# Queries' spill and stack transfers issued by ScalarE, keys' by SyncE

### What does this kernel compute?

```python
Q = (x @ Wq.T + bq).reshape(b, s, H, hd)
K = (x @ Wk.T + bk).reshape(b, s, H, hd)
V = (x @ Wv.T + bv).reshape(b, s, H, hd)
Qt = jnp.einsum('bqhf,hfg->bqhg', Q, W_cross)
scores_cross = jnp.einsum('bqhd,bkhd->bhqk', Qt, K)
K_mixed = jnp.einsum('hfg,bkhg->bkhf', M, K)
scores_conv = jnp.einsum('bqhf,bkhf->bhqk', Q, K_mixed)
scores = (gt * scores_cross + (1.0 - gt) * scores_conv) * scale
scores = jnp.where(causal[None, None], scores, -jnp.inf)
attn = jax.nn.softmax(scores, axis=-1)
out = jnp.einsum('bhqk,bkhd->bqhd', attn, V).reshape(b, s, H * hd)
return out @ Wo.T + bo
```

### What was edited?

The three queries' spills and the two queries' stack transfers of each half are issued by ScalarE, as units in its list; SyncE keeps the keys'. Spills of keys and of queries have a semaphore each, and the stacks of either wait for their own three. row_scores waits for all four stacks as before. In ScalarE's list 0.spill_queries comes behind 1.ln_rstd.3, 0.stack_queries between 1.scaled.4 and 1.axT, and both of the second half behind 2.scaled_w1. The other units keep their order.

```diff
     n += [("PE", "ax_turn"), ("ACT", "axT"), ("PE", "k_in"), ("PE", "q_in"), ("ACT", "k_high"), ("DVE", "k_split"), ("SP", "spill_keys"),
-          ("ACT", "q_high"), ("DVE", "q_split"), ("SP", "spill_queries"), ("PE", "v_in"), ("ACT", "v_ext"), ("SP", "restack")]
+          ("ACT", "q_high"), ("DVE", "q_split"), ("ACT", "spill_queries"), ("PE", "v_in"), ("ACT", "v_ext"), ("SP", "stack_keys"), ("ACT", "stack_queries")]
...
-        0.ln_rstd.3 1.fxT 0.ln_rstd.4 0.scaled.4 1.fg_tanh.0 1.fg_tanh.2 0.axT 1.fg_tanh.1 0.k_high 0.q_high 1.ln_rstd.3 1.ln_rstd.4 1.scaled.4 1.axT
-        1.k_high 1.q_high 2.scaled_w1 1.v_ext 0.max_cols 0.v_ext 0.exps.1.0 0.exps.0.1 0.exps.0.0 0.exps.1.1 0.exps.2.0 0.o_cols.1 0.exps.2.1
+        0.ln_rstd.3 1.fxT 0.ln_rstd.4 0.scaled.4 1.fg_tanh.0 1.fg_tanh.2 0.axT 1.fg_tanh.1 0.k_high 0.q_high 1.ln_rstd.3 0.spill_queries 1.ln_rstd.4
+        1.scaled.4 0.stack_queries 1.axT 1.k_high 1.q_high 2.scaled_w1 1.spill_queries 1.stack_queries 1.v_ext 0.max_cols 0.v_ext 0.exps.1.0
...
-        2.fetch.11 2.fetch.10 2.bias_rows 0.spill_keys 0.spill_queries 0.restack 1.spill_keys 1.spill_queries 1.restack 0.max_spill 0.max_stack
-        1.max_spill 1.max_stack 0.v_moved.0.0 0.v_moved.0.1 1.v_moved.0.0 1.v_moved.0.1 0.v_moved.1.0 0.v_moved.1.1 1.v_moved.1.0 1.v_moved.1.1
+        2.fetch.11 2.fetch.10 2.bias_rows 0.spill_keys 0.stack_keys 1.spill_keys 1.stack_keys 0.max_spill 0.max_stack 1.max_spill 1.max_stack
...
+        def spill(eng, t, src, which, signal):
+
+            part = blocks(A(src, 2).bitcast(BF16), HALF)
+            for c, (a, n) in which.items():
+                to = own(split_scratch)[t, :, c:c + abs(n), :]
+                of = part[:, a:a + n, :] if n > 0 else part[:, a:a + 1, :].to_broadcast([P, -n, HALF])
+                eng.dma_start(to, of).then_inc(signal, 16)
+
+        def stack(eng, t, e, to, signal):
+
+            eng.dma_start(to[e * 64:e * 64 + STACK, :, tokens()],
+                          own(split_scratch)[t].rearrange("(e a f) c n -> e (f c) a n", e=2, a=PAIRS)[e]).then_inc(signal, 16)
 
...
+                def spill_queries():
+
+                    act.wait_ge(*at("q_split"))
+                    spill(eng, 0, QPARTS, {0: (0, -3), 3: (1, -2), 5: (2, 1)}, dma_sem("queries_spilled"))
+
+                def stack_queries():
+
+                    act.wait_ge(*landed("queries_spilled", 3))
+                    for e in range(2):
+                        stack(eng, 0, e, query_stack[:, :, e, :], dma_sem("stacked"))
+
...
-                def spill(name, t, src, which):
-
-                    sp.wait_ge(*at(name + "_split"))
-                    part = blocks(A(src, 2).bitcast(BF16), HALF)
-                    for c, (a, n) in which.items():
-                        to = own(split_scratch)[t, :, c:c + abs(n), :]
-                        of = part[:, a:a + n, :] if n > 0 else part[:, a:a + 1, :].to_broadcast([P, -n, HALF])
-                        eng.dma_start(to, of).then_inc(dma_sem("spilled"), 16)
-
                 def spill_keys():
-                    spill("k", 1, KPARTS, {0: (0, 3), 3: (0, 2), 5: (0, 1)})
-
-                def spill_queries():
-                    spill("q", 0, QPARTS, {0: (0, -3), 3: (1, -2), 5: (2, 1)})
-
-                def restack():
-
-                    sp.wait_ge(*landed("spilled", 6))
-                    for t in (1, 0):
-                        for e in range(2):
-                            stack = query_stack[:, :, e, :] if t == 0 else key_stack
-                            eng.dma_start(stack[e * 64:e * 64 + STACK, :, tokens()],
-                                          own(split_scratch)[t].rearrange("(e a f) c n -> e (f c) a n", e=2, a=PAIRS)[e]).then_inc(dma_sem("stacked"), 16)
+
+                    sp.wait_ge(*at("k_split"))
+                    spill(eng, 1, KPARTS, {0: (0, 3), 3: (0, 2), 5: (0, 1)}, dma_sem("keys_spilled"))
+
+                def stack_keys():
+
+                    sp.wait_ge(*landed("keys_spilled", 3))
+                    for e in range(2):
+                        stack(eng, 1, e, key_stack, dma_sem("stacked"))
 
```

More of the change, by code:

```diff
@@ L238 @@
         2.mixed 0.ln_rstd.2 0.scaled.2 1.h_tanh 1.u_tanh 0.fxT 0.fg_tanh.2 0.fg_tanh.0 0.fg_tanh.1 1.ln_rstd.1 2.centred 1.ln_rstd.2 1.scaled.2
-        0.ln_rstd.3 1.fxT 0.ln_rstd.4 0.scaled.4 1.fg_tanh.0 1.fg_tanh.2 0.axT 1.fg_tanh.1 0.k_high 0.q_high 1.ln_rstd.3 1.ln_rstd.4 1.scaled.4 1.axT
-        1.k_high 1.q_high 2.scaled_w1 1.v_ext 0.max_cols 0.v_ext 0.exps.1.0 0.exps.0.1 0.exps.0.0 0.exps.1.1 0.exps.2.0 0.o_cols.1 0.exps.2.1
-        1.max_cols 0.o_cols.0 0.exps.3.0 0.exps.3.1 0.o_cols.2 0.o_cols.3 1.exps.0.2 0.aoT 1.exps.0.0 0.ln_rstd.5 1.exps.0.1 0.ln_rstd.6 1.exps.0.3
@@ L242 @@
[L242 to L253, removed]
@@ L254 @@
-        1.var_rstd.1 1.gelu.1.2 1.gelu.1.0 1.gelu.1.1 0.ln_rstd.7 1.ln_rstd.7
+        0.ln_rstd.3 1.fxT 0.ln_rstd.4 0.scaled.4 1.fg_tanh.0 1.fg_tanh.2 0.axT 1.fg_tanh.1 0.k_high 0.q_high 1.ln_rstd.3 0.spill_queries 1.ln_rstd.4
+        1.scaled.4 0.stack_queries 1.axT 1.k_high 1.q_high 2.scaled_w1 1.spill_queries 1.stack_queries 1.v_ext 0.max_cols 0.v_ext 0.exps.1.0
+        0.exps.0.1 0.exps.0.0 0.exps.1.1 0.exps.2.0 0.o_cols.1 0.exps.2.1 1.max_cols 0.o_cols.0 0.exps.3.0 0.exps.3.1 0.o_cols.2 0.o_cols.3 1.exps.0.2
@@ new lines @@
+        0.aoT 1.exps.0.0 0.ln_rstd.5 1.exps.0.1 0.ln_rstd.6 1.exps.0.3 0.scaled.6 1.exps.1.0 0.shift_a.0 1.o_cols.0 1.exps.1.2 0.qk_sq.0.0.0
+        1.exps.1.1 0.qk_sq.0.0.1 1.exps.2.0 0.qk_sq.0.1.1 1.exps.1.3 0.inv_norm.0.0 1.exps.2.1 0.qk_sq.0.1.0 1.o_cols.1 1.exps.2.2 1.exps.2.3
+        1.exps.3.0 1.exps.3.1 1.o_cols.2 1.exps.3.2 1.exps.3.3 0.inv_norm.0.1 1.o_cols.3 0.lkT.0.0 0.lqT.0.0 1.aoT 0.lqT.0.1 1.ln_rstd.5 0.lkT.0.1
+        1.ln_rstd.6 1.scaled.6 0.l_exp.0.0.0 1.shift_a.0 0.lv.0.0 0.l_exp.0.0.1 1.qk_sq.0.0.0 1.qk_sq.0.0.1 0.lpT_a.0.0 0.lpT_b.0.0 0.l_exp.0.1.1
@@ new lines @@
+        0.l_exp.0.1.0 0.lv.0.1 1.qk_sq.0.1.0 1.inv_norm.0.0 1.qk_sq.0.1.1 0.lpT_a.0.1 0.lpT_b.0.1 1.lv.0.1 1.lv.0.0 1.lkT.0.0 0.loT.0.0 1.lqT.0.0
+        1.inv_norm.0.1 0.loT.0.1 1.l_exp.0.0.0 1.lkT.0.1 0.shift2_a.0 1.lqT.0.1 0.centred_sq.0 1.l_exp.0.0.1 1.lpT_a.0.0 1.lpT_b.0.0 0.var_ln.0
+        0.var_rstd.0 1.l_exp.0.1.0 1.l_exp.0.1.1 0.gelu.0.1 1.lpT_b.0.1 1.lpT_a.0.1 0.gelu.0.0 1.loT.0.0 0.gelu.0.2 1.loT.0.1 0.shift_a.1
+        0.qk_sq.1.0.0 1.shift2_a.0 0.qk_sq.1.0.1 1.centred_sq.0 1.var_ln.0 0.lv.1.0 1.var_rstd.0 0.qk_sq.1.1.1 0.qk_sq.1.1.0 0.inv_norm.1.0 1.gelu.0.2
@@ new lines @@
+        1.gelu.0.1 1.gelu.0.0 0.lqT.1.0 0.lkT.1.0 0.lv.1.1 0.inv_norm.1.1 1.shift_a.1 1.qk_sq.1.0.1 0.l_exp.1.0.0 1.qk_sq.1.0.0 0.lkT.1.1 0.lqT.1.1
+        0.l_exp.1.0.1 1.lv.1.0 1.qk_sq.1.1.1 1.inv_norm.1.0 0.lpT_b.1.0 0.lpT_a.1.0 1.qk_sq.1.1.0 0.l_exp.1.1.1 0.l_exp.1.1.0 1.lkT.1.0 1.lqT.1.0
+        0.lpT_a.1.1 0.lpT_b.1.1 1.inv_norm.1.1 1.lv.1.1 0.loT.1.0 1.l_exp.1.0.1 1.l_exp.1.0.0 1.lqT.1.1 1.lkT.1.1 1.lpT_b.1.0 0.loT.1.1 1.lpT_a.1.0
+        1.l_exp.1.1.0 1.l_exp.1.1.1 0.shift2_a.1 1.lpT_a.1.1 1.lpT_b.1.1 0.centred_sq.1 1.loT.1.0 0.var_ln.1 0.var_rstd.1 1.loT.1.1 0.gelu.1.0
@@ L255 @@
+        1.shift2_a.1 0.gelu.1.2 0.gelu.1.1 1.centred_sq.1 1.var_ln.1 1.var_rstd.1 1.gelu.1.2 1.gelu.1.0 1.gelu.1.1 0.ln_rstd.7 1.ln_rstd.7
     """,
@@ L263 @@
         0.load 1.load 2.fetch.0 2.fetch.2 2.fetch.3 2.fetch.1 2.fetch.8 2.fetch.5 2.fetch.4 2.fetch.6 2.fetch.7 2.fetch.12 2.fetch.9 2.fetch.13
-        2.fetch.11 2.fetch.10 2.bias_rows 0.spill_keys 0.spill_queries 0.restack 1.spill_keys 1.spill_queries 1.restack 0.max_spill 0.max_stack
-        1.max_spill 1.max_stack 0.v_moved.0.0 0.v_moved.0.1 1.v_moved.0.0 1.v_moved.0.1 0.v_moved.1.0 0.v_moved.1.1 1.v_moved.1.0 1.v_moved.1.1
-        0.store 1.store
+        2.fetch.11 2.fetch.10 2.bias_rows 0.spill_keys 0.stack_keys 1.spill_keys 1.stack_keys 0.max_spill 0.max_stack 1.max_spill 1.max_stack
+        0.v_moved.0.0 0.v_moved.0.1 1.v_moved.0.0 1.v_moved.0.1 0.v_moved.1.0 0.v_moved.1.1 1.v_moved.1.0 1.v_moved.1.1 0.store 1.store
     """,
@@ L1675, in _ @@
                     decay, gate_tanh, centred, mixed, scaled_w1, scaled, xrT, sp_abs, sp_exp, sp_ln, sp_inv, bc_high, bc_mid, b_rows, da, last, q_cols, k_cols, mx_tanh, z_tanh, r_tanh, u_tanh, v_tanh, h_tanh, fg_tanh, score_exp,
-                    probsT, fxT, axT, k_high, q_high, v_ext, max_cols, exps, o_cols, aoT, shift_a, shift2_a, qk_sq, lv, lqT, lkT, l_exp, lpT_a, lpT_b, loT,
+                    probsT, fxT, axT, k_high, q_high, v_ext, max_cols, spill_queries, stack_queries, exps, o_cols, aoT, shift_a, shift2_a, qk_sq, lv, lqT, lkT, l_exp, lpT_a, lpT_b, loT,
                     centred_sq, var_ln, var_rstd, gelu, ln_rstd, inv_norm)}})
@@ L1919, in store @@
                     eng.dma_start(out_v[half[0]], blocks(A(OUT))).then_inc(dma_sem("stored"), 16)
-                run("SP", {f.__name__: f for f in (fetch, bias_rows, load, spill_keys, spill_queries, restack, max_spill, max_stack, v_moved, store)})
```

(1 more changed line is left out.)

### What does the profiler show before the change?

One profiled execution on the slowest core, in us unless ns is written; L12 is line 12 of the kernel. 1 busy time (PEld: TensorE's weight loads), 2 busy tenths in 40 slices (PEclk: granted clock), 3 DMA queues, 4 the chain that ended last, 5 costly groups with the idle time before them and its releaser, 6 DMA issues.

```text
span 261.2 us, 4817 instructions; the slowest of 8 cores (256.3 to 261.2 us)
## 1 busy us (share of the span) xinstructions
PE 209.2 (80%) x1796; PEld 147.7 (57%) x1796; DVE 164.5 (63%) x362; ACT 173.3 (66%) x438; POOL 87.0 (33%) x109
## 2 busy tenths in 40 slices
PE   0653979986786734878978999999999989999982
PEld 0431847865665523735545456558777565788761
DVE  2789999965262524969940473477425988834454
ACT  2597975645856953003358898898692987986790
POOL 9657897894000000000000066038100484830000
PEclk9985599999977995879999999999999999999996
DMA  6996000000000059610000000005000010110001
GB/s 130 255 362 235 1 4 0 0 0 3 0 1 0 1 162 202 106 20 5 0 10 0 3 0 3 0 24 118 8 3 0 20 43 0 43 45 3 0 0 41
DMA packets 9831, 12.08 MB, mean 46 GB/s; under 512 B 1025, under 2 KB 8266, under 8 KB 9674
## 3 DMA queue, kind: packets, MB, share of 16 engines
q1 hardware_dynamic: 9808, 11.78, 17.4%
HBM read 8.02 MB, written 1.88 MB: 38 GB/s over the span
## 4 chain that ended last, share of the span: by engine, by line
PE 47%; DVE 21%; ACT 16%; DMA 7%; issue 5%; SPq 2%; POOL 0%; DVEq 0%; POOLq 0%
PE psum L558 9%; PE psum L877 6%; DVE neg_max L1243 5%; DVE area L1151 4%; PE psum L881 3%; PE psum L972 3%; PE psum L843 3%; ACT L1370 2%; PE psum L947 2%; PE psum L660 2%; PE psum L826 2%; PE psum L934 2%; DMA query_stack<-split_scratch 2%; DMA wts<-in_wts 2%; PE psum L913 2%
## 5 line engine op out<-in xcount | busy, mean ns | idle before, releaser
L558 PE MATMUL psum<-cst,area 128*128 128x128 f32 x198 | 30.3, 283 | 8.9 <-ACT area L1433 5.8
L558 PEld LDWEIGHTS psum<-cst,area 128*128 128x128 f32 x198 | 22.5, 144 | 17.0 <-ACT area L1433 6.5
L1577 ACT ACTIVATE area<-psum 128x1024 f32<-128x1024 f32 (+1 forms) x24 | 20.8, 879 | 14.2 <-PE psum L784 11.2
L1793 POOL TENSOR_TENSOR x_res<-x_res,mv 128x256 f32<-128x256 f32 x2 | 1.2, 612 | 82.5 <-ACT y_res L1433 82.5
L1243 DVE TENSOR_REDUCE neg_max<-psum 128x2 f32<-128x1024 f32 (+3 forms) x22 | 23.3, 1122 | 5.9 <-PE psum L784 5.7
L1828 POOL TENSOR_TENSOR area<-area 128x512 f32<-128x512 f32 x8 | 10.2, 1274 | 46.2 <-DVE area L1291 46.2
L1818 POOL TENSOR_TENSOR area<-area 128x512 f32<-128x512 f32 x16 | 20.3, 1286 | 8.3 <-DVE area L1151 4.0
L801 PE MATMUL psum<-key_stack,query_stack 128*128 128x128 bf16 (+3 forms) x64 | 16.4, 354 | 7.2 <-issue 3.6
L1370 ACT ACT_TABLE_LOAD x15 | 19.2, 1283 | 1.0 <-PEq L2026 0.7
L1634 ACT ACTIVATE area<-psum,lmax 128x128 f32<-128x128 f32 x64 | 17.7, 386 | 2.9 <-DVE lmax L1303 2.9
L784 PE MATMUL psum<-bcst 128*128 128x128 bf16 x128 | 18.7, 237 | 0.0
(11 more groups left out here) (258 smaller groups left out, 557.4 us busy)
## 6 DMA issues: line engine op xcount, KB each, us to landing
wts<-in_wts SPq DMA_DIRECT2D x1, 3114.0 KB, 19.0
l_vals_moved<-l_vals SPq DMA_DIRECT2D x14, 130.0 KB, 2.3
staged_tab<-in_tab SPq DMA_DIRECT2D x1, 768.0 KB, 7.8
split_scratch<-area SPq DMA_DIRECT2D x4, 192.0 KB, 2.6
key_stack<-split_scratch SPq DMA_DIRECT2D x4, 192.0 KB, 3.6
query_stack<-split_scratch SPq DMA_DIRECT2D x4, 192.0 KB, 4.8
staged_ints<-in_ints SPq DMA_DIRECT2D x1, 576.0 KB, 9.6
split_scratch<-area SPq DMA_DIRECT2D x4, 128.0 KB, 2.4
```

Of the source, the lines that this page charges most:

```text
L558: ins = nc.tensor.transpose(ps[:, j * 128:(j + 1) * 128], src[:, j * 128:(j + 1) * 128], ident)
L1577: fn(head_probs(g, jk).rearrange("p i e n -> p e i n"), ps, ACT.Exp).then_inc(sem("exps"), 1)
```

### How long did it take before?

| what | value |
|---|---|
| time, median of 3 | 263.87 us (263.85 to 264.06) |
| profiled execution | 263.28 us; its slowest core's span 261.2 us |
| spans of the 8 cores | 256.3 to 261.2 us |
| busy, share of span | TensorE 80%, ScalarE 66%, VectorE 63%, GpSimd 33% |
| chain that ended last | PE 47%, DVE 21%, ACT 16%, DMA 7% |
| 90 to 100 us | PE 3.96 us busy, DVE 4.62, ACT 6.76; granted clock 0.84; 16 DMA engines 60% |
| 100 to 113 us | PE 8.08 us busy, DVE 8.40, ACT 0.88; granted clock 0.73; DMA 66% |
| 113 to 131 us | PE 16.76 us busy, DVE 16.46, ACT 5.17; granted clock 0.91; DMA 1% |

### Did it help?

Change in run time: +0.48%.

The changed kernel took 265.59 us (median of 20 runs, 263.67 to 266.97) against 264.08 us for the kernel before, run beside it (20 runs). The ratio is 1.0048 with a 95% interval of 1.0029 to 1.0067, so it is about 1.3 us slower, where 262.5 us was forecast. The ratios here compare the means of the executions and leave out those in a slower state of the chip, so they differ a little from the ratios of the medians. The page shown is of its slowest core, core 4, whose span is 264.4 us (core 1 and 261.2 us before).

The account below looks back on a forecast made before the run. The second half's path through spills, stacks and 14 VectorE maxima was taken to bound the kernel. +1.3, -0.85 and -2.0 gave about -1.5 us at its landing, 1.3 reaching the end: 262.5 us, range 261.0 to 264.6.

Parts of the forecast that it names:

- That the keys' stacks would go out about 1.3 us earlier: First half, SyncE: keys' spills issued in 1.44 us, against 2.88 for all six; keys' stacks start about 1.3 us earlier.
- That the first half's last landing would gain 1.2 us: First half's stacks before its scores: bytes and DMA engines stay the same, so the last landing gains only 1.2 us.
- That the queries' stacks would gain the keys' 0.85 us of issues: Queries' stacks no longer stand behind the keys' issues, 0.85 us, also taken off the second half's path.
- That ScalarE's share of the work would put the copy off by 1.3 us: ScalarE before axT: 3 x 0.48 us issues, half hidden, plus 0.98 us for two stacks; second half's keys 1.3 us later.
- That the second half would win back 0.85 + 2.0 = 2.85 us between its keys and its scores: Second half's path to its stacks: 0.85 us of key issues removed, 2.0 us from spills queueing less behind first half's stacks.
- That a shift at the second half's landing would reach the end: Of about -1.5 us at the second half's landing, 1.3 us reaches the end, VectorE being free early enough.
- The way to the other side: ScalarE waits until queries' spills land behind keys' stacks, near 98; axT slips 3 us, 265.0 us; slower by over 0.2%: 0.25.

### Why was the prediction wrong?

The main cause of the slower time is ScalarE's order. ScalarE works through its list in order, and the change makes it issue the first half's three queries' spills (the writes to DRAM), wait until they land, and issue two stacks (the reads back), all ahead of the second half's norm factors and of the copy axT that feeds that half's keys. Counted from the start of k_high, ScalarE's first step on the first half's keys, and averaged over the eight cores, that copy moved from 6.96 to 8.73 us, and the second half's own k_high from 8.49 to 10.42. With only the first half's queries on ScalarE the kernel took 266.26 us, ratio 1.0063 to the kernel before; with only the second half's it took 262.95 us, ratio 0.9936; with no transfer moved, but ScalarE busy for two times 1.49 us at the same places, it took 266.73 us, ratio 1.0069.

Point by point, in the same means:

- **That the keys' stacks would go out about 1.3 us earlier** held: 4.65 for 6.37 us in the first half, 1.72 us earlier.
- **That the first half's last landing would gain 1.2 us** was too much: its scores began 0.73 us earlier (12.20 for 12.93).
- **That the queries' stacks would gain the keys' 0.85 us of issues** failed in the first half, where they went out at 7.82 for 7.27 us. They waited for spills issued after the keys', and on the profiled core these took 3.44 us to land after the last issue. In the second half, counted from its own k_high, they went out 1.36 us earlier (17.51 - 10.42 = 7.09 for 16.94 - 8.49 = 8.45).
- **That ScalarE's share of the work would put the copy off by 1.3 us** had the right mechanism and too small a size: 1.77 us for the copy and 1.93 us for the second half's k_high. Half of the three issues and the two stack issues were counted, but the wait for the landing between them had no term. On the profiled core the three issues cost 1.61 - 0.68 = 0.93 us beyond the wait that was there, and the wait for the spills with two issues 1.55 - 0.53 = 1.02 us.
- **That the second half would win back 0.85 + 2.0 = 2.85 us between its keys and its scores** was the step that failed most, by its size. It won back 1.35 us: from k_high to the scores it took 22.54 - 8.49 = 14.05 us before and 23.12 - 10.42 = 12.70 after. So the sum was +1.93 - 1.35 = +0.58 us, not +1.3 - 2.85, about -1.5. The two terms were read from the slowest core before, which had the longest such stretch of the eight: 112.95 - 97.66 = 15.29 us, where the shortest took 12.98. Against that core the slowest one after did win back 2.46 us (114.39 - 101.56 = 12.83): its spills landed 1.87 us sooner after their last issue (2.47 for 4.34), though that issue ended 0.82 us later behind k_high. The cores that had waited less had less to win.
- **That a shift at the second half's landing would reach the end** held. The last maxima moved by 0.82 us, and from there to the end it took 130.56 us before and 130.95 after.

The way to the other side that the prediction named was ScalarE waiting for spills that land behind the keys' stacks, the copy 3 us later, 265.0 us. That is what happened in kind, with the copy only 1.77 us later; the time came out at 265.59.

ScalarE's queue was not needed for a gain. With every transfer on SyncE and only the waits split, the kernel took 263.07 us, ratio 0.9938, and from the second half's k_high to its scores it took 21.19 - 8.66 = 12.53 us, no worse than the 12.70 with two queues. The Trainium skill, in DMA: Bandwidth & Descriptors, section Issuing engines are not separate DMA queues, says that transfers started by different engines interleave on the same 16 DMA engines, so that starting them from several only saves the time to start them. The runs agree: 12.70 us with two queues and 12.53 with one, while three issues cost ScalarE 1.48 us.

One thing does not close. The two halves tried singly give +0.63% and -0.64%, next to nothing together, while the whole change gave +0.48%; in the stage they give +2.39 and -1.24 us at the last maxima, together +1.15, against 0.82 for the whole. The change was timed on another occasion than the two halves, and its profiled cores also spent 0.39 us more behind the stage. Nor need the parts add up, as with the second half's queries alone on ScalarE VectorE had become the limit on all eight cores. How much each of these accounts for stays open; the sign of each part does not hang on it.

### What carries over to other kernels?

A transfer issued from a compute engine costs that engine its issue time, and a wait put in front of a second transfer costs it everything behind that wait in its list. Before moving such a pair, look at what stands next in that engine's list and who waits for it; here the wait belonged to one half of the tokens and the work behind it to the other. Where one wait covers two sets of transfers, try splitting the wait on the engine that already issues them: here that gave as large a gain as the better half of the move (0.62% and 0.64%). On the slowest core the path then was VectorE's through the second half's 16 maxima, so still earlier stacks of that half would have brought nothing there. And before sizing a term from one core, read the same stretch on all of them: here it took 12.98 to 15.29 us in one execution.

### What was not expected of the hardware?

- The same issues take different times. On SyncE or ScalarE an issue of a first-half spill took about 0.44 to 0.5 us (1.32 and 1.48 us for three), but ScalarE's three in the second half took 1.55 to 2.79 us over the cores of the changed kernel, and SyncE's six took 4.02 and 4.10 us on two cores of the kernel with ScalarE held up, where the other six took 2.85 to 3.15 and those of before 2.86 to 3.10. Whether this comes of earlier transfers still under way was not tried.
- In the kernel with two copies of 128x640 on ScalarE beside the first half's spills that half's stacks went out 0.83 us later (7.20 for 6.37 us behind k_high), though none of these transfers was touched and SyncE's issues took the same 2.9 us. The buffer for the copies' output is declared ahead of the others, so these may lie elsewhere too; which of the two slowed the landing wasn't tried.
- A longer wait ahead of the second half's scores can cost more than itself, as TensorE's clock falls in it. On cores 2 and 4 before the change TensorE stood idle 1.60 and 1.65 us there, the granted clock between 108 and 112 us was 1.00, and from the scores to the last maxima it took 16.81 us. With the first half's queries alone on ScalarE TensorE stood idle 4.19 and 4.93 us on cores 1 and 7, the clock between 114 and 118 us was 0.50, the lower of its two levels (1.2 and 2.4 GHz), a pair of the 384-column products took 0.84 to 0.85 us for 0.49, and the same stretch took 18.62 us. In the means it took 17.46 us before and 18.35 in that kernel, so about 0.9 of its 2.39 us came in behind the scores.
- Cores of one execution reach the same place at different times: before the change, core 4 started its first k_high at 86.38 us and core 1 at 89.16. Between 20 and 40 us the granted clock was 1.00 on the one and 0.70 on the other. The slowest core is picked from such a spread, which is wider than the effect of the change, and this is why the stage was read from its own start.
